# Reordering ScalarE around two layer norms: turned tokens ahead of a K unit's squares, and two weight roundings behind the router's exponent

**Trace summary.** The page is one execution under the profiler, slowest core; times in us unless marked ns, Lnnn a source line. Parts: engine busy times, 40 slices in busy tenths (PEclk is TensorE's granted clock), DMA queues, the critical chain, the costliest instruction groups (busy, mean ns, idle before and its releaser), DMA issues.

```text
span 242.8 us, 4419 instructions
## 1 busy us (share of the span) xinstructions
PE 231.8 (95%) x1720; PEld 158.0 (65%) x1725; DVE 112.7 (46%) x331; ACT 114.7 (47%) x320; POOL 29.6 (12%) x49
## 2 busy tenths in 40 slices
PE   6999989999799999999998999999999999999893
PEld 6778766777545366643486888875776767755651
DVE  1989633555179250424333430014672626066862
ACT  4589240655823241352379873225656567501210
POOL 1000002222402011043132440000000000001000
PEclk9999999999999999999999999999999999999999
DMA  6999934945949999989992000004999100013000
GB/s 214 371 402 420 406 157 152 352 193 199 376 136 377 402 429 421 421 287 372 424 431 120 0 1 24 22 0 127 383 422 378 80 0 0 3 30 147 5 3 22
DMA packets 12357, 52.86 MB, mean 218 GB/s; under 512 B 1264, under 2 KB 4720, under 8 KB 7344
## 3 DMA queue, kind: packets, MB, share of 16 engines
q1 hardware_dynamic: 11824, 51.72, 55.5%
q10 hardware_dynamic: 512, 0.85, 1.0%
HBM read 52.44 MB, written 0.13 MB: 216 GB/s over the span
## 4 chain that ended last, share of the span: by engine, by line
PE 87%; ACT 5%; DVE 3%; issue 2%; DMA 2%; DVEq 0%; ACTq 0%
PE ps L366 33%; PE ps L669 6%; PE ps L605 6%; PE ps L517 6%; PE ps L650 5%; PE ps L626 4%; PE ps L418 4%; PE ps L567 3%; PE ps L660 3%; PE ps L375 3%; PE ps L395 2%; DMA kT<-in_kv 2%; PE ps L639 1%; ACT ksq L1130 1%; ACT wsp L1146 1%
## 5 line engine op out<-in xcount | busy, mean ns | idle before, releaser
L366 PE MATMUL ps<-wsp,cts 128*128 128x512 f32 x372 | 93.1, 399 | 0.0
L366 PEld LDWEIGHTS ps<-wsp,cts 128*128 128x128 f32 x372 | 67.8, 188 | 16.2 <-issue 2.1
L1011 DVE CUSTOM_DVE_ANT_0 r<-ps,kn 128x512 f32<-128x512 f32 x16 | 11.1, 691 | 29.3 <-PE ps L650 29.3
L769 DVE TENSOR_SCALAR kn<-kn,sc 128x128 f32<-128x128 f32 x64 | 13.9, 279 | 13.8 <-POOL sc L1326 13.7
L1130 ACT ACTIVATE ksq<-kn 128x128 f32<-128x128 f32 x64 | 19.0, 298 | 0.5
L1275 ACT ACTIVATE r<-r,sc 128x512 f32<-128x512 f32 x16 | 11.6, 724 | 16.1 <-DVE sc L1011 16.1
L1135 ACT ACTIVATE V<-ps 128x512 f32<-128x512 f32 x16 | 9.4, 595 | 18.2 <-PE ps L366 18.1
L669 PE MATMUL ps<-r,V 128*128 128x128 f32 x128 | 17.0, 277 | 0.1
L1326 POOL TENSOR_TENSOR sc<-sc 128x4 f32<-128x4 f32 x16 | 16.6, 1039 | 1.3
L650 PE MATMUL ps<-kT,r 128*128 128x512 f32 x32 | 16.5, 602 | 0.0
L669 PEld LDWEIGHTS ps<-r,V 128*128 128x128 f32 x128 | 15.5, 192 | 0.5 <-ACT r L1284 0.5
(11 more groups left out here) (227 smaller groups left out, 300.2 us busy)
## 6 DMA issues: line engine op xcount, KB each, us to landing
ring<-in_items SPq DMA_DIRECT2D x32, 1024.0 KB, 8.5
lastw<-in_l1w SPq DMA_DIRECT2D x5, 1024.0 KB, 12.3
kT<-in_kv SPq DMA_DIRECT2D x9, 256.0 KB, 7.1
V<-in_ctx SPq DMA_DIRECT2D x2, 1024.0 KB, 9.9
kT<-in_kv SPq DMA_DIRECT2D x4, 512.0 KB, 10.4
lastw<-in_items SPq DMA_DIRECT2D x2, 1024.0 KB, 7.8
r<-in_fb SPq DMA_DIRECT2D x1, 1408.0 KB, 5.6
V<-in_kv SPq DMA_DIRECT2D x2, 512.0 KB, 9.6
```

Source lines behind the costliest of these rows:

```text
L366: mm = pe.matmul(unit_bank(u), a, w, start=(kc == 0 and q == 0), stop=(kc == KC - 1 and q == 2))
L769: ins = dve.tensor_scalar(cols, cols, rk[v % 2][:, g:g + 1], None, ALU.mult)
```

**Starting point.**

| | before |
|---|---|
| median of 3 runs | 244.57 us (243.29 to 245.73) |
| profiled execution, own time | 244.66 us |
| its span | 242.8 us |
| granted TensorE clock | 0.999 |
| PE busy | 231.8 us, 95% |
| PE weight loads busy | 158.0 us, 65% |
| DVE busy | 112.7 us, 46% |
| ACT busy | 114.7 us, 47% |
| chain that ended last: PE / ACT / DVE / DMA | 87% / 5% / 3% / 2% |

**Reference program.**

```python
x = x + L0_xattn(layernorm(x), ctx)   # fake-quantized matmul with the context
x = x + L0_attn(layernorm(x))         # self attention, 32 heads of 16
x = x + L0_ffn(layernorm(x))          # router: softmax, 2 of 4 groups, 2 of 16 experts; 16 experts + a shared one
x = x + L1_xattn(layernorm(x), ctx)   # K = ctx @ Wk.T, V = ctx @ Wv.T (8 heads of 128), K RMS-normed
x = x + L1_attn(layernorm(x))
x = x + L1_ffn(layernorm(x))
```

**Patch.** The quarter that ends K unit 0 (the last of the 8 in the stage `mix`) becomes a stage `mix2` of its own. TensorE still computes it in the same place; ScalarE evacuates it behind `copy_xT(1)` instead of ahead. The roundings of pieces 14 and 15 (the two halves of the third weight part, 1024 columns each) stood behind K unit 5, ahead of `copy_xT(2)`; they now stand behind the exponent of the router's softmax. The work itself is the same.

```diff
-FILL = [("start", 4), ("start2", 4), ("start3", 6), ("quant", 4), ("quant2", 10), ("mix", 8), ("ln1", 1), ("heads", 3), ("soft1", 6), ("pv1", 3),
+FILL = [("start", 4), ("start2", 4), ("start3", 6), ("quant", 4), ("quant2", 10), ("mix", 7), ("mix2", 1), ("ln1", 1), ("heads", 3), ("soft1", 6), ("pv1", 3),
...
-        ACT_SPLIT_AFTER = {4: (13,), 13: (14, 15), 18: (16,), 21: (17,)}
+        ACT_SPLIT_AFTER = {4: (13,), 18: (16,), 21: (17,)}
         DVE_SPLIT_AFTER = {14: (14, 15), 18: (16,), 21: (17,)}
...
             mm.then_inc(s["mix_done"], 1)
             fill("mix")
+            fill("mix2")
...
             normalise(1)
             evac("mix")
+            evac("mix2")
             evac("ln1")
...
             evac("mix")
             copy_xT(1)
+            evac("mix2")
             evac("ln1")
...
             act.activation(re, lg, ACT.Exp, bias=rz[:, 0:1], accum_out=rz[:, 1:2]).then_inc(s["re_done"], 1)
+            split(14)
+            split(15)
...
-            for name in ("mix", "ln1", "heads", "soft1", "pv1"):
+            for name in ("mix", "mix2", "ln1", "heads", "soft1", "pv1"):
                 evac(name)
```

**After the run.** The edit saved 1.2% of the run time.

| | before | after |
|---|---|---|
| median | 243.93 us (242.52 to 245.73, 4 runs) | 241.63 us (240.43 to 242.20, 4 runs) |
| ratio after to before | | 0.9879, 95% interval 0.9832 to 0.9925 |
| profiled execution, own time | 244.66 us | 242.20 us |
| its span | 242.8 us | 240.3 us |
| PE / DVE / ACT busy | 231.8 / 112.7 / 114.7 us | 230.8 / 112.7 / 114.6 us |

The ratio is 2.95 us of 243.93 (1.8 to 4.1 us). The change was timed once more on another chip (last experiment): 0.9853, interval 0.9809 to 0.9896. Ratios and counts of executions leave out those more than 1.5% above the fastest of their kernel; medians take in all.

What follows compares the result with a forecast made beforehand. The prediction took TensorE, busy 95% of the span, to bound the kernel. It took 244.57 us, less 2.6 us for two closed waits, plus 0.2 us for weights: 242.2 us, range 240.9 to 243.9.

Steps and rivals of the forecast that it cites:

- two waits of TensorE were closed: TensorE's waits for ScalarE's copies of turned tokens, first and third layer norm, should close: 1.0 + 1.6 = 2.6 us.
- what moves away is longer than the wait: At both copies on ScalarE: squares of 1.28 us against 1.0 us, roundings of 1.89 against 1.6 us; both waits close.
- the moved work has room: Roundings land between exponent and SiLU table load, before 4.83 us of ScalarE waiting; nothing needs K unit 0 for several us.
- the gain travels to the end: After the two copies, TensorE is mostly released by its own earlier work, slot loads included, so 2.6 us should reach the end.
- the weights' share: At the weight ring, readers already wait 1.1 us for transfers; an earlier TensorE can wait longer, allowed for with 0.2 us.

Runs made afterwards that it cites:

- last experiment: The kernel after, unedited, timed again beside the kernel before on another chip: ratio 0.9853 (0.9809 to 0.9896), median 240.75 us.
- each part alone: Kernel after with the roundings back in their old place: ratio 0.9922, 242.90 us; kernel before with only the roundings moved: 0.9901, 242.34 us.

**Why the prediction was right, and where it was short.**

The change copies the turned tokens of two layer norms out of PSUM earlier on ScalarE, by moving the copy and squares of one K unit (128 context tokens' keys) and two weight roundings behind them. The prediction took 2.6 us for it, less 0.2 us for weights: 242.2 us. Measured were 241.63 us against 243.93 us before, ratio 0.9879 (0.9832 to 0.9925), 2.95 us.

**The main cause: two waits of TensorE were closed.** TensorE waited 1.0 us and 1.6 us for ScalarE's two copies; after the change both rows are gone from its waits. With 17 of the 34 weight loads cut to half in both kernels, so that TensorE waits for weights in neither trace, the changed kernel's trace is 2.7 us shorter than the unchanged one's, read from the first matmul behind the twelve that start the program to the end; the quotient of the timed ratios is 0.9895, 2.6 us (some 0.8 to 4.3 us). Running the roundings once more ahead of the copy as a mere delay, while those whose results are used stayed late, brought the wait of 1.6 us back and a time of 242.77 us, the same as with the earlier first copy alone (242.90 us). The fastest executions, each against the fastest of the unchanged kernel on the same chip, differ by the closed waits too: 1.1 us with the first copy alone (241.67 against 242.78 us), 1.7 us with the roundings moved alone (241.07), 1.1 us with the delay put back (241.65) and 2.7 us with the whole change (240.00 against 242.69 us).

**The step that what moves away is longer than the wait, so that both waits close: right.** What TensorE's weight loads still wait at the two places is 0.37 us each, about the copy's own 0.38 to 0.39 us.

**The step that the moved work has room: right.** The roundings, 1.99 us long, now run behind the exponent of the router's softmax, and ScalarE still waited 2.96 us for VectorE ahead of the SiLU that follows (4.83 us before). VectorE took the low halves of these weights 4.9 us after the roundings ended (70.78 against 65.86 us).

**The step that the gain travels to the end: right; the weights' share is open.** The prediction allowed 0.2 us for longer waits for weights. In the profiled execution of the changed kernel two transfers took back 0.95 us each, in its second trace they took 0.8 us of 2.6. But waits of this kind vary between executions: the unchanged kernel lost 0.5 us to one in its second trace, and 1.0 us with throwaway matmuls in its waits for the copies. With the 17 loads cut, the unchanged kernel got faster by 1.0 us (0.0 to 2.0), and the changed one measured 0.9854 beside 0.9853 and 0.9879 with all weights. So nothing shows that the closed waits lengthen them on the mean, and nothing rules it out.

**The term that was missing: the clock.** The prediction priced an idle TensorE by the idle time alone. The granted clock is the share of its full clock that TensorE gets. In a second trace of the unchanged kernel it fell to 0.50 behind the wait of 1.55 us, that is from 2.4 to 1.2 GHz, and the 16 expert matmuls behind it took 5.33 instead of 3.63 us. The Trainium skill's page "TensorE: Matmul & The Clock Gate" (Part 1: The HAM clock gate) states that this gate passes either half of the clock's pulses or all of them, and no ratio between; the stretch at 0.50 agrees. Keeping both waits but filling them with throwaway matmuls gained 1.0 us (ratio 0.9959, 0.9923 to 0.9995), and none of 12 executions then had a mean clock of 0.993 or less, against 29 of 86 with both waits idle and none of 14 with both closed. Such falls are also the likely reason why each part alone gave about 0.9 us more than its wait (1.9 us for 1.0, 2.4 us for 1.6): closing either wait removed most of these falls (2 of 22 executions with the router's wait alone, none of 11 with the first alone). That a single fall needs both waits is an inference from these counts, not shown.

The sizes fit only in part. On the chip of the two parts the executions with a mean clock of 0.998 or more averaged 243.96 us unchanged (only 4 of them), 242.87 us with the first copy alone and 242.32 us with the roundings alone: 1.1 and 1.6 us less, the waits and no more. But the 11 of 24 unchanged executions at 0.993 or less were on mean only 0.9 us longer than the other 13, which makes some 0.4 us of the 0.9. The rest stays open. The measured 2.95 us itself is not clear of the waits' 2.6 us (its interval begins at 1.8).

**A right sum for a partly wrong reason in the traces.** The two profiled executions differ by 2.5 us, about the 2.4 us that were predicted. But 1.9 us of that came from the start of the program, where the same twelve matmuls took 4.96 us in the one and 3.02 us in the other, and 1.9 us were lost to weights. Both kernels show both kinds of start: a second trace of the unchanged kernel began fast, and one of the changed kernel with the 17 loads cut began slowly. That the two spans differ by about the predicted sum is luck. Only the experiments, not the pair of traces, show that some 2.6 us belong to the change.

**What to carry to other kernels.**

On an engine that works through one queue in order, put the short copy that the busiest engine waits for ahead of longer work that nobody needs yet; the gain is the wait row of the waiting engine, if the work moved away is at least as long and lands in front of idle time. Price an idle TensorE by the wait and by what its clock may do behind it, and where a wait can't be closed, throwaway matmuls in it can be worth something by themselves (here 1.0 us of 245, between 0.1 and 1.9). Before a difference of two spans is put down to a change, compare the stretches ahead of it: here 1.9 us of 2.5 lay there.

**What was not expected of the hardware.**

- A wait of 1.55 us on TensorE was followed by a lower granted clock in one trace of the unchanged kernel (0.86, 0.50 and 0.79 in three stretches of 2 us), and by none in its other trace and in that with the 17 loads cut, which have the same waits.
- The first twelve matmuls of 512 columns took 4.96 us in one trace and 3.02 us in another of the same instructions, while the granted clock of the stretch reads 1.00 in both: at the start the rate has to be read from the matmuls' durations.
- A load of 1 MB landed 5.2 us after its issue with no transfer under way ahead of it, and 10.5 us after it with others queued ahead (issued at 64.9 and at 77.0 us in the trace of the changed kernel).
